# Attention front and order of products in an eight-core gated block: query transposed at once, ten ups ahead

## What was changed

- Query: the projection of x goes straight into a transposed bank with padded weights. It is not scaled by 1/std; instead four more products add a row that holds the standard deviation, which meets a row of the keys that holds k times bq. The score normalisation removes the scale, and its epsilon is multiplied by the standard deviation.
- Biases: bias_o is formed first and bias_c is one product of the centring matrix with it.
- Two splits (up_lo of piece 0, rw_lo) move from VectorE to GpSimd. Of the casts of up to its high part, VectorE keeps piece 0, ScalarE takes piece 1 (earlier than its two casts of before), and pieces 2 to 7 are cast by DMA, where it was 4 to 7.
- TensorE: the high products of two pairs, not of half a pair on each side of the sums of squares, and the second half of the attention output stand around the sums of squares and before the logits.
- Ten up pairs go ahead of the downs instead of thirteen; pairs 10 to 16 stand between downs 0 to 6. The squares follow a table. The routed weights are transposed one up later.
- Warming products: 8, 1, 3 and 1 in four places, where there were 7 in one.

```diff
...
-AHEAD = 13
-UP_AFTER = {1: 13, 2: 14, 3: 15, 4: 16}
-ROUTED_WEIGHTS = 7
+AHEAD = 10
+UPS_BEFORE = {1: (10,), 2: (11, 12), 3: (13,), 4: (14,), 5: (15,), 6: (16,)}
+SQUARES_BY = {2: 1, 5: 2, 8: 3, 9: 5, 10: 7, 12: 8, 13: 10, 14: 11, 15: 13, 16: NPAIR}
+ROUTED_WEIGHTS = 8
 SHARED_WEIGHTS = 2
-SQ_EARLY = 5
-SQ_LEAD = 6
 G_LEAD = 3
-WARM = [7, 0, 0, 0, 0, 0, 0]
-UP_HI_DVE = (0, 1)
-UP_HI_ACT = (2, 3)
-UP_LO_EARLY = 5
-UP_LO_REST = 6
+WARM = [8, 1, 3, 1]
+UP_HI_DVE = (0,)
+UP_HI_ACT = (1,)
+UP_LO_EARLY = 3
+UP_LO_REST = 5
...
-        wq_c = sb("wq_c", [P, D])
+        wq_pad = sb("wq_pad", [P, DP])
...
-        rstd1 = sb("rstd1", [P, NT])
-        q_pad = sb("q_pad", [P, NT, DP])
+        std_pad = sb("std_pad", [P, NT, DP])
         qT = sb("qT", [P, P])
-        wk_pad = sb("wk_pad", [P, DP])
-        bk_pad = sb("bk_pad", [1, NT, DP])
+        k_pad = sb("k_pad", [P, 2, DP])
+        k_bq = sb("k_bq", [P, 2, D])
...
         xT_ps = x2c_ps
         wqc_ps = banks[:, 0, 0:D]
-        y_ps = heads_of(banks[:, 2, :])
         kT_ps = bkA[:, 0:P]
-        qT_ps = banks[:, 1, 0:P]
+        yT_ps = banks[:, 1, 0:P]
         m2_ps = o_ps[:, 0:2 * H]
-        bias_ps, bias_o_ps = banks[:, 3, 0:1], banks[:, 3, 1:2]
-        q_n = y_ps
...
                                pattern=[[-1, P]], channel_multiplier=1).then_inc(s_ident, 1)
-            pool.memset(wk_pad[:], 0.0).then_inc(s_pads, 1)
-            pool.memset(bk_pad[:], 0.0).then_inc(s_pads, 1)
+            pool.memset(wq_pad[:], 0.0).then_inc(s_pads, 1)
+            pool.memset(k_pad[:], 0.0).then_inc(s_pads, 1)
+            pool.memset(std_pad[:], 0.0).then_inc(s_pads, 1)
             pool.memset(ones_row[:], 1.0).then_inc(s_pads, 1)
-            pool.memset(q_pad[:], 0.0).then_inc(s_zero, 1)
             pool.memset(pT[:], 0.0).then_inc(s_zero, 1)
             pool.memset(neg_half[:], -0.5).then_inc(s_half, 1)
             pool.memset(pos_half[:], 0.5).then_inc(s_half, 1)
             pool.memset(g_top[:], ABSENT).then_inc(s_zero, 1)
             pool.memset(ones_col[:], 1.0).then_inc(s_zero, 1)
-            pool.wait_ge(s_pads, 3)
+            pool.wait_ge(s_pads, 4)
             pool.wait_ge(l_pa, 16)
-            pool.tensor_copy(wk_pad[:, 0:D], par("wk")).then_inc(s_pad, 1)
-            pool.tensor_copy(bk_pad[:, :, 0:D], par("bk")[0:1].unsqueeze(1).to_broadcast([1, NT, D])).then_inc(s_pad, 1)
+            pool.tensor_copy(k_pad[:, :, 0:D], pa_s[:].rearrange("p (i c) -> p i c", i=2)[:, :, D:]).then_inc(s_kpad, 1)
             pool.wait_ge(s_half, 2)
 
             pool.wait_ge(s_ve, 1)
-            pool.tensor_tensor(rstd1[:], ve[:], neg_half[:], ALU.pow).then_inc(s_rstd1, 1)
-
+            pool.tensor_tensor(std_pad[:, :, D], ve[:], pos_half[:], ALU.pow).then_inc(s_std, 1)
 
             pool.wait_ge(s_var, 1)
             pool.tensor_tensor(sigma[:], var_s[:], pos_half[:], ALU.pow).then_inc(s_sigma, 1)
 
+            up_low(pool, 0)
             for p in range(len(UP_PIECES)):
                 if p not in UP_HI_DVE and p not in UP_HI_ACT:
                     pool.dma_start(up_hi[:, UP_PIECES[p], :], up[:, UP_PIECES[p], :]).then_inc(s_hicast[p], 16)
 
-            for p in range(1, UP_LO_EARLY):
+            up_low(pool, 1)
+            pool.wait_ge(s_rwhi, 1)
+            pool.tensor_tensor(rw_lo[:], par("rwT"), rw_hi[:].bitcast(F32), ALU.subtract).then_inc(s_rwlo, 1)
+            for p in range(2, UP_LO_EARLY):
                 up_low(pool, p)
 
             pool.wait_ge(s_v2, 1)
@@ -476,11 +472,11 @@
             act.wait_ge(s_nmean, 1)
             act.activation(wout_c, par("wout"), ACT.Identity, bias=nmean[:]).then_inc(s_wc, 1)
 
-            act.wait_ge(s_qTp, 1)
-            act.copy(qT[:], qT_ps).then_inc(s_qT, 1)
             act.wait_ge(s_m2p, 1)
             act.wait_ge(s_tg, 1)
             act.activation(m2[:], m2_ps, ACT.Copy, scale=tg[:, 0:1]).then_inc(s_m2, 1)
+            for p in UP_HI_ACT:
+                up_high(act, act.copy, p)
             act.copy(rw_hi[:], par("rwT")).then_inc(s_rwhi, 1)
 
             for i in range(2):
@@ -492,14 +488,12 @@
             for i in range(2):
                 act.wait_ge(s_vwp, i + 1)
                 act.copy(vw[:, 2 * i:2 * i + 2, :], vw_ps[i]).then_inc(s_vw, 1)
-            act.wait_ge(s_zero, 5)
+            act.wait_ge(s_zero, 4)
             for i in range(2):
                 act.wait_ge(s_pTp, i + 1)
                 act.copy(pT[0:SEQ, i, 0, :], pT_ps[i][0:SEQ]).then_inc(s_pT0, 1)
-            for p in UP_HI_ACT:
-                up_high(act, act.copy, p)
-
-            act.wait_ge(s_bias, 1)
+
+            act.wait_ge(s_bias, 2)
             for i in range(2):
                 act.wait_ge(s_x2c, i + 1)
                 act.activation(x_hi[:, HALF[i]], x2h_ps[i], ACT.Identity, bias=bias_c[:]).then_inc(s_xhi, 1)
...
-            relu(0)
             done = 0
-            for j in range(1, AHEAD):
+            for j in range(NPAIR):
                 relu(j)
-                if done < min(SQ_EARLY, (j + 1) // 2):
-                    square(done)
-                    done += 1
-            for k in range(NPAIR):
-                while done < min(NPAIR - len(UP_AFTER) + sum(v < k for v in UP_AFTER), k + SQ_LEAD + 1):
-                    square(done)
-                    done += 1
-                if k in UP_AFTER:
-                    relu(UP_AFTER[k])
+                for s in range(done, SQUARES_BY.get(j, done)):
+                    square(s)
+                done = SQUARES_BY.get(j, done)
 
...
 
+            dve.wait_ge(s_pads, 4)
             dve.wait_ge(s_wqcp, 1)
-            dve.tensor_copy(wq_c[:], wqc_ps).then_inc(s_wqc, 1)
-
-            dve.wait_ge(s_yp, 1)
-            dve.wait_ge(s_rstd1, 1)
-            dve.tensor_tensor(q_n, y_ps, rstd1[:].unsqueeze(2).to_broadcast([P, NT, D]), ALU.mult).then_inc(s_qn, 1)
-            dve.wait_ge(s_zero, 2)
-            dve.wait_ge(s_qn, 1)
-            dve.tensor_tensor(q_pad[:, :, 0:D], q_n, par("bq").unsqueeze(1).to_broadcast([P, NT, D]),
-                              ALU.add).then_inc(s_q, 1)
+            dve.tensor_copy(wq_pad[:, 0:D], wqc_ps).then_inc(s_wqc, 1)
+            dve.wait_ge(l_pa, 16)
+            dve.tensor_tensor(k_bq[:], pa_s[:].rearrange("p (i c) -> p i c", i=2)[:, :, D:],
+                              par("bq").unsqueeze(1).to_broadcast([P, 2, D]), ALU.mult).then_inc(s_kbq, 1)
+            dve.wait_ge(s_kbq, 1)
+            dve.tensor_reduce(k_pad[:, :, D], k_bq[:], AX.X, ALU.add).then_inc(s_kpad, 1)
+
+            dve.wait_ge(s_std, 1)
+            dve.tensor_scalar(eps, std_pad[:, :, D], SIGMA_EPS * float(H) ** 0.5, None, ALU.mult).then_inc(s_eps, 1)
             dve.wait_ge(s_kTp, 1)
             dve.tensor_copy(kT[:].rearrange("p b k -> p (b k)"), kT_ps).then_inc(s_kT, 1)
+            dve.wait_ge(s_yTp, 1)
+            dve.tensor_copy(qT[:], yT_ps).then_inc(s_yT, 1)
 
             dve.wait_ge(l_mask, 16)
             dve.tensor_scalar(mask_t[:], mask_u8[:], MASK_TERM, None, ALU.mult).then_inc(s_maskt, 1)
@@ -591,10 +581,17 @@
             dve.wait_ge(s_scmv, NT)
             dve.tensor_scalar(var_s[:], sc_mv[:, :, 1], float(SEQ) / (SEQ - 1), 0.0, ALU.mult, ALU.max).then_inc(s_var, 1)
 
+            dve.tensor_scalar(neg_mean, sc_mv[:, :, 0], -1.0, None, ALU.mult).then_inc(s_negm, 1)
+            dve.wait_ge(s_biasp, 1)
+            dve.wait_ge(s_tg, 1)
+            dve.tensor_scalar(bias_o[:], bias_o_ps, par("bout"), tg[:, 0:1], ALU.add, ALU.mult).then_inc(s_bias, 1)
             for p in UP_HI_DVE:
                 up_high(dve, dve.tensor_copy, p)
+            dve.wait_ge(s_biasp, 2)
+            dve.tensor_copy(bias_c[:], bias_c_ps).then_inc(s_bias, 1)
             dve.wait_ge(s_sigma, 1)
-            dve.tensor_scalar(sig_e, sigma[:], SIGMA_EPS * float(H) ** 0.5, None, ALU.add).then_inc(s_sige, 1)
+            dve.wait_ge(s_eps, 1)
+            dve.tensor_tensor(sig_e, eps, sigma[:], ALU.add).then_inc(s_sige, 1)
             dve.wait_ge(s_sige, 1)
             dve.reciprocal(rz[:], sig_e).then_inc(s_rz, 1)
             dve.wait_ge(s_rz, 1)
@@ -603,8 +600,8 @@
                 dve.scalar_tensor_tensor(out=z_s[:, t, :], in0=sc_ps[:, t, :], scalar=rz[:, t:t + 1],
                                          in1=mask_t[:, t, :], op0=ALU.mult, op1=ALU.add).then_inc(s_z, 1)
                 if t == 0:
-                    dve.scalar_tensor_tensor(out=shift[:], in0=sc_mv[:, :, 0], scalar=-1.0, in1=rz[:],
-                                             op0=ALU.mult, op1=ALU.mult).then_inc(s_shift, 1)
+                    dve.wait_ge(s_negm, 1)
+                    dve.tensor_tensor(shift[:], neg_mean, rz[:], ALU.mult).then_inc(s_shift, 1)
...
                 dve.tensor_copy(pT[SEQ:P, i, 1, :], pT_ps[i][SEQ:P]).then_inc(s_pT1, 1)
-            dve.wait_ge(s_biasp, 2)
-            dve.wait_ge(s_tg, 1)
-            dve.tensor_scalar(bias_c[:], bias_ps, tg[:, 0:1], None, ALU.mult).then_inc(s_bias, 1)
```

(94 more changed lines are left out.)

## The program it belongs to

```python
x = x + tanh(g_xattn) * xattn(layernorm(x), ctx, ctx)
x = x + tanh(g_ffn) * ffn(layernorm(x))

# xattn: one head of width 8, tiled 16 times
q, k, v = query @ Wq + bq, key @ Wk + bk, value @ Wv + bv
scores = einsum('bqd,bkd->bqk', q, k) / sqrt(128)
scores = (scores - mean) / (std(ddof=1) + 1e-8)        # over the keys
attn = softmax(scores + where(mask, -1e-32, 0))
out = tile(attn @ v, 16) @ Wout + bout

# ffn: 64 experts of 64, top 4 of 8 groups, top 8 experts; and a shared one of 256
scores = sigmoid(x @ router_w.T)                        # c: chosen ones, normed, * 2.5
routed = sum_e c[:, e] * (relu(x @ up_w[e])**2 @ down_w[e])
shared = relu(x @ shared_up_w)**2 @ shared_down_w
```

## The kernel as it stood

| what | before |
|---|---|
| median of 3 runs | 84.4 us |
| lowest and highest | 84.02 and 84.6 us |
| the profiled execution, its own time | 82.81 us |
| its span, slowest core | 80.7 us |
| TensorE busy | 71.6 us (89%) |
| VectorE busy | 59.9 us (74%) |
| ScalarE busy | 43.7 us (54%) |
| GpSimd busy | 41.0 us (51%) |
| mean granted TensorE clock, that core | 0.915 |

### Profiler output for the unedited kernel

The page is one execution under the profiler, slowest core; times in us unless marked ns, Lnnn a source line. Parts: engine busy times, 40 slices in busy tenths (PEclk is TensorE's granted clock), DMA queues, the critical chain, the costliest instruction groups (busy, mean ns, idle before and its releaser), DMA issues.

```text
span 80.7 us, 1043 instructions; the slowest of 8 cores (78.5 to 80.7 us)
## 1 busy us (share of the span) xinstructions
PE 71.6 (89%) x314; PEld 53.5 (66%) x314; DVE 59.9 (74%) x139; ACT 43.7 (54%) x60; POOL 41.0 (51%) x55
## 2 busy tenths in 40 slices
PE   6978899894999999999999999999998879879930
PEld 2265777692997888888887658888867548548420
DVE  2273568895207899986995299999999999998070
ACT  4246123886407297999898997786998000000000
POOL 6413099469871220394043548993396694870000
PEclk9998555999755699999999999999999999999999
DMA  0879899961799799700058707707774976950003
GB/s 9 242 178 216 272 315 328 344 147 34 198 393 242 227 372 424 287 0 0 0 191 319 272 10 260 260 0 256 268 260 154 361 264 229 345 205 0 0 0 130
DMA packets 5477, 16.17 MB, mean 200 GB/s; under 512 B 864, under 2 KB 1376, under 8 KB 5472
## 3 DMA queue, kind: packets, MB, share of 16 engines
q0 software_dynamic: 3024, 10.36, 37.1%
q1 hardware_dynamic: 2304, 5.49, 23.7%
q10 hardware_dynamic: 144, 0.26, 0.9%
HBM read 6.67 MB, written 0.26 MB: 86 GB/s over the span
## 4 chain that ended last, share of the span: by engine, by line
PE 53%; DVE 12%; POOL 11%; issue 10%; DMA 4%; POOLq 3%; ACT 2%; DVEq 0%; ACTq 0%
PE banks L884 11%; PE banks L878 10%; PE banks L879 10%; PE banks L897 6%; DMA x_s<-in_x_tok 4%; POOL g_hi L443 4%; POOL g_lo L458 4%; PE banks L913 3%; POOLq L142 3%; PE banks L906 3%; PE banks L907 3%; POOL sigma L421 2%; PE banks L930 1%; POOL rstd L417 1%; ACT ctxT_v L508 1%
## 5 line engine op out<-in xcount | busy, mean ns | idle before, releaser
L878 PE MATMUL banks<-x_hi,up_hi 128*128 128x512 f32 x34 | 15.2, 448 | 0.0
L884 PE MATMUL banks<-x_lo,up_hi 128*128 128x512 f32 x34 | 14.2, 423 | 0.0
L879 PE MATMUL banks<-x_hi,up_lo 128*128 128x512 f32 x34 | 14.0, 412 | 0.0
L356 POOL TENSOR_TENSOR up_lo<-up_raw,up_hi 128x512 fp32r<-128x512 f32 (+1 forms) x7 | 10.1, 1454 | 6.2 <-DVE vw L743 4.4
L528 ACT ACTIVATE own<-banks 128x1024 f32<-128x1024 f32 x10 | 10.0, 1029 | 3.6 <-PE banks L884 3.5
L655 DVE TENSOR_TENSOR own<-own,banks 128x1024 f32<-128x1024 f32 x8 | 9.7, 1216 | 2.5 <-ACT own L532 2.5
L906 PE MATMUL banks<-g_hi,dn_hi 128*128 128x512 f32 x28 | 11.0, 393 | 0.0
L907 PE MATMUL banks<-g_hi,dn_lo 128*128 128x512 f32 x28 | 11.0, 392 | 0.0
L913 PE MATMUL banks<-g_lo,dn_hi 128*128 128x512 f32 x26 | 9.0, 427 | 2.2 <-POOL g_lo L458 1.5
L532 ACT ACTIVATE own<-own 128x1024 f32<-128x1024 f32 x10 | 10.2, 1055 | 0.0
L443 POOL DMA_DIRECT2D g_hi<-own x7 | 3.9, 551 | 9.1 <-DVE own L655 9.1
(11 more groups left out here) (162 smaller groups left out, 132.8 us busy)
## 6 DMA issues: line engine op xcount, KB each, us to landing
g_hi<-own POOLq DMA_DIRECT2D x7, 512.0 KB, 3.1
g_hi<-up_raw POOLq DMA_DIRECT2D x4, 512.0 KB, 3.4
up_raw<-in_up SPq DMA_DIRECT2D x3, 512.0 KB, 8.4
g_hi<-dn_raw POOLq DMA_DIRECT2D x3, 512.0 KB, 3.3
dn_raw<-in_dn SPq DMA_DIRECT2D x2, 640.0 KB, 5.1
dn_hi<-dn_raw POOLq DMA_DIRECT2D x2, 640.0 KB, 7.6
up_hi<-in_up POOLq DMA_DIRECT2D x3, 256.0 KB, 4.9
up_raw<-in_up SPq DMA_DIRECT2D x1, 640.0 KB, 11.7
```

What stands on the lines that cost most here:

```text
L356: eng.tensor_tensor(up_lo[:, UP_PIECES[p], :], up_raw[:, UP_PIECES[p], :], up_hi[:, UP_PIECES[p], :].bitcast(F32), ALU.subtract).then_inc( ...
L878: pe.matmul(h, up_hi[:, i, :], x_hi[:], start=True, stop=False)
L879: pe.matmul(h, up_lo[:, i, :], x_hi[:], start=False, stop=False)
L884: ins = pe.matmul(h, up_hi[:, i, :], x_lo[:], start=False, stop=True)
```

## Timing with the edit

The kernel now needs 3.6% more time.

The changed kernel takes 87.37 us (median of 4 runs, 86.91 to 88.26) against 84.21 us for the kernel before on the same chip: a ratio of 1.036, 95% interval 1.024 to 1.049, so it is slower. Executions that were disturbed on one die are in the medians of this text and not in its ratios, and a ratio is left out where too few others remain.

What follows compares the result with a forecast made beforehand. TensorE and small attention steps bound the kernel to about 33 us; from 56.4 to 72.1 us VectorE's gating and low parts do. Gains 0.4 + 1.0 + 1.6 + 1.5 = 4.5 us, less 1.0 us: 80.9 us, range 78.0 to 84.0 us.

Steps and rivals of the forecast that it cites:

- four gains: Query path 0.4 us, VectorE and TensorE work before the sums of squares 1.0, clock 1.6, wait for squares 1.5: 4.5 us.
- 1.0 us given back: Loss of 1.0 us: GpSimd issues six weight casts and splits more, weights may come later; fp32 downs may wait for g.
- The query path: Query: two small VectorE steps (0.20 and 0.19 us) dropped, the 0.48 us transpose becomes four products; about 0.4 us.
- Work taken off VectorE ahead of x_lo: Before the sums of squares: two splits go to GpSimd, dense products fill TensorE's 1.07 us idle time; together 1.0 us.
- the first two steps: The query path, 0.4 us, and VectorE's splits to GpSimd with dense products before the sums of squares, 1.0 us.
- Half of what the lower clock costs: TensorE from 20.7 to 27.5 us: 512-column products around the logits bring back half of 3.3 us, 1.6 us.
- these three steps: The gains up to the first gating: query path 0.4 us, splits and dense products 1.0 us, TensorE's clock 1.6 us.
- Ten ups ahead with squares by a table: Ups and squares: ten ahead instead of thirteen, squares by table, take most of VectorE's 2.46 us wait: 1.5 us.
- The way to the other side: Clock stays lower through 27.5 us and beyond, later GpSimd splits hold up the ups: time ends at 85.5 us.

## Looking back

### Why the prediction was wrong

Forecast: 80.9 us, faster, from four gains (0.4 + 1.0 + 1.6 + 1.5 us) less 1.0 us given back. Measured: 87.4 us, 3.6% slower. **The main cause is that the down weights came late.** The change casts six pieces of up weights by DMA instead of four, and the loads of the down weights wait for the last of these casts: on the slowest core they start at 23.19 us instead of 19.58 us. The first split of down weights (the subtraction that gives their low part) stands in VectorE's in-order program ahead of nearly all of the gating; VectorE idled 4.89 us in front of it there, and not at all before. With two casts taken back from the DMA (done by ScalarE, and one of GpSimd's splits later) that wait was 0.21 us and the kernel took 82.0 us: 1.9% faster than before, not 3.6% slower. With only the wait of the loads moved to an earlier cast VectorE idled 1.78 us there and the kernel took 84.2 us.

Point by point:

- *The query path gives 0.4 us.* As forecast: the scores start at 7.94 instead of 8.35 us.
- *Work taken off VectorE ahead of x_lo, and dense products in TensorE's idle time before the sums of squares, give 1.0 us.* Right in kind, too small: the sums of squares start 2.45 us earlier, where the first two steps together foretold 1.4 us; 1.75 us of it is there already at the first up. Two things went unnamed. One of the two splits, 64 columns wide, took VectorE 1.29 us beside GpSimd's splits of up weights; a split of 512 columns takes VectorE 0.68 us, and the 64 columns take GpSimd 0.37 us now. So most of the 1.29 us was no work, and VectorE and GpSimd were in each other's way already before the change. And TensorE's clock from 8 to 16 us rose from 0.62 to 1.00; no run tells what each gave.
- *Half of what the lower clock costs between 20.7 and 27.5 us comes back, 1.6 us.* The clock came back whole, 1.00 instead of 0.52, where half was forecast, and TensorE's 3.3 us with it. The stage from the sums of squares to the routing weights' transposes became only 1.9 us shorter (14.62 against 16.53 us), as it now also holds half of the attention output, one product more and 0.42 us idle. TensorE was 4.4 us ahead at the transposes (31.97 against 36.33 us) and VectorE 2.9 us at its first gating (30.55 against 33.46 us), about the 3.0 us of these three steps. That the 512-column products around the logits raised the clock is argued: it changed together with the warming products and the rest of the front.
- *Ten ups ahead with squares by a table take 1.5 us of VectorE's 2.46 us wait for a square.* Wrong: the wait moved, to 2.54 us at 56.4 us. A table fixes the order, not when TensorE gets to an up; and with ten ahead TensorE stood still for 4.04 us in front of pair 2's low part. With the order of before alone put back the kernel took 84.8 us instead of 87.4; with two casts taken back and GpSimd's splits of down weights moved to VectorE, the two orders were within 1 us (82.1 and 81.3 us).
- *1.0 us is given back because GpSimd issues six casts and splits more, so weights may arrive later.* **This is the step that failed.** The mechanism was named but not followed through: not to SyncE's wait for the last cast, and from there not to VectorE's order. The 1.0 us was read from no row; with two casts taken back the kernel took 5.4 us less, with only the loads started earlier 3.2 us less. In the kernel before, the first cast down weights landed at about 31.5 us by an estimate (cast issued at 23.94 us, 7.6 us to landing in the median of its size), 3.1 us before VectorE came for them at 34.65 us. The faster front brought VectorE there 2.8 us sooner, which uses up that slack. And the cast went out 6.6 us later: 3.6 us because the loads started later, 3.0 us because the first load itself took longer, which is open. It landed 6.2 us after its issue, 1.4 us quicker than the estimate for before. 3.1 - 2.8 - 6.6 + 1.4 = -4.9 us, the wait.
- *Not in the sum at all: VectorE and GpSimd in each other's way.* The first low part of an activation pair took 3.95 to 3.99 us instead of 1.21 us on all eight cores, as GpSimd ran two splits of down weights beside it. With those splits moved to VectorE the low part took 1.21 us and the kernel 84.4 us, 3.0 us less, although VectorE had more to do. In the Trainium skill, the page "SBUF — State Buffer", section "SBUF: two separate sides", states that VectorE with two SBUF inputs and GpSimd take turns on a shared port pair, by a lock and not by sharing. The trace agrees on the blocking: VectorE ended 1.09 us after GpSimd did. It differs in length: by the page the lock is held for one instruction, and here VectorE seems to have got no turn through two splits and the DMA issue between them. The first split of down weights met GpSimd too, and took 2.37 us instead of 1.39 us before. With two casts taken back it took 0.69 to 0.79 us on the five cores where the weights were in time, so this part came with the late weights.
- *The way to the other side, a clock that stays low and late splits of up weights.* Its 85.5 us came nearer than the forecast, but not by its path: the clock was full up to 48 us, and no up waited for a low part of its weights.

VectorE's own ledger on core 5 closes. Its last low part starts at 76.40 us instead of 73.03 us, 3.4 us later, and from there both kernels need 7.7 us. Pair 1 is gated 2.0 us later (2.9 us won by the front and 0.9 us of an old wait gone, against 4.9 us of wait for weights and 1.0 us more for the split); the first low part takes 2.7 us more; the waits for squares are 3.2 us (2.54 and 0.68) instead of 2.46 us, 0.8 us more; and two later low parts that took 2.43 and 2.24 us before, beside GpSimd's, take 1.22 us, 2.2 us less. 2.0 + 2.7 + 0.8 - 2.2 = 3.3 us.

What is only argued: that the lower clock after the 4.04 us gap (0.72 over 48 to 60 us) is a result of that gap, and what it cost. Over all runs, the 16 cores on which TensorE stood 3.15 to 4.07 us in front of a low part all show a lower clock in 48 to 60 us (0.72 to 0.89), and the 24 cores on which it stood at most 1.64 us all show 1.00. In between both occur: with two casts taken back, 2.70 us with 0.88 on the slowest core and 2.69 us with 1.00 on core 0. Gap and lower clock go together, but no run changed one without the other.

### What to carry to other kernels

When a front gets faster, look at what the next stage's data waits for, and follow each wait to its end: a transfer gated on "the last of these" moves with every piece added to the list, and an in-order engine turns one late tile into a delay of all that stands behind it. The cheap sign is a DMA share that falls (here 0.92 to 0.30 on the slowest core) in the stretch in which something later is still missing. Where VectorE subtracts one SBUF tile from another while GpSimd runs tensor operations, look for a row that takes longer than its like: the 1.29 us for 64 columns showed it before the change. And compare the cores of one run first: the spread from 78.4 to 84.1 us already pointed to the cause.

### What the runs showed of the hardware

- A VectorE subtraction of two SBUF tiles that met GpSimd's took 3.95 us for 1.21 us of work, ending 1.09 us after two GpSimd splits and a DMA issue between them. With those splits moved away it took 1.21 us. And a subtraction that begins 0.23 us into a GpSimd DMA issue can go either way: 3.79 us on core 0, 1.21 us on core 3 of one execution, spans 80.0 and 76.5 us.
- VectorE's gating, which reads one operand from PSUM, was not stretched: 1.21 us at 52.68 us, beside a split of GpSimd at 52.51 us, as everywhere else.
- A VectorE subtraction of only 64 columns took 1.29 us beside GpSimd's splits; GpSimd itself did it in 0.37 us after the change.
- After the change TensorE kept its full clock from 0 to 48 us on the slowest core; before, it showed 0.52 over 20.7 to 27.5 us. In both kernels the logits are twelve 64-column products in a row; ahead of them stand eight 512-column products now, where there were four. Which part of the changed front did it, no run separates.
